# A graph attention kernel on eight cores: trimmed first load, packing ahead of the weights, a buffer filled on VectorE, keys by pairs of quarters, a bank for the product, and new orders

**Profiler page.** The page is one execution under the profiler, slowest core; times in us unless marked ns, Lnnn a source line. Parts: engine busy times, 40 slices in busy tenths (PEclk is TensorE's granted clock), DMA queues, the critical chain, the costliest instruction groups (busy, mean ns, idle before and its releaser), DMA issues.

```text
span 175.6 us, 2328 instructions; the slowest of 8 cores (172.7 to 175.6 us)
## 1 busy us (share of the span) xinstructions
PE 108.5 (62%) x530; PEld 60.8 (35%) x530; DVE 110.3 (63%) x509; ACT 116.2 (66%) x175; POOL 100.1 (57%) x195
## 2 busy tenths in 40 slices
PE   0027751853969457395986537986917877498630
PEld 0011110221533232133542216554704745477420
DVE  0059969987976646885735378688485499416510
ACT  7046744997598696849899919999613744465520
POOL 8996003840704878787858850642787188853410
PEclk9999985599656966758579858699985899759995
DMA  5599999999999999999999999930110011000000
GB/s 172 172 312 320 338 338 334 338 336 328 343 322 347 327 331 317 331 324 320 336 328 336 307 328 349 321 155 6 40 39 9 6 35 46 7 20 21 11 22 26
DMA packets 7766, 38.20 MB, mean 217 GB/s; under 512 B 1647, under 2 KB 2842, under 8 KB 3524
## 3 DMA queue, kind: packets, MB, share of 16 engines
q1 hardware_dynamic: 6440, 35.81, 60.2%
q0 software_dynamic: 1248, 2.17, 5.7%
q10 hardware_dynamic: 60, 0.03, 0.1%
HBM read 37.82 MB, written 0.52 MB: 218 GB/s over the span
## 4 chain that ended last, share of the span: by engine, by line
DVE 23%; POOL 22%; PE 17%; DMA 13%; issue 12%; ACT 7%; SPq 1%; POOLq 0%; DVEq 0%; ACTq 0%
POOL work L616 15%; DMA work<-x,idx 9%; DMA a_sb<-a 4%; PE bank L1280 4%; PE bank L1196 3%; PE bank L1270 3%; POOL root L628 3%; PE bank L1293 2%; DVE edge_half L1055 2%; ACT work L714 2%; DVE V L845 2%; ACT mask_ring L691 2%; DVE top L875 2%; PE bank L1291 1%; DVE bn L964 1%
## 5 line engine op out<-in xcount | busy, mean ns | idle before, releaser
L691 ACT ACTIVATE mask_ring<-adj_ring,neg_half 127x2048 bf16<-127x2048 int32 (+1 forms) x33 | 65.5, 1994 | 18.3 <-DMA adj_ring<-adj 11.6
L616 POOL DMA_INDIRECT work<-x,idx x39 | 41.9, 1075 | 33.2 <-DVE idx L958 23.3
L1196 PE MATMUL bank<-mask_ring,pack_w 128*128 128x512 bf16 x128 | 47.3, 509 | 19.5 <-ACT mask_ring L691 14.3
L1196 PEld LDWEIGHTS bank<-mask_ring,pack_w 128*128 128x128 bf16 x128 | 13.1, 119 | 44.5 <-ACT mask_ring L691 21.7
L714 ACT ACTIVATE work<-work,shift,root 128x128 f32<-128x128 f32 x39 | 16.3, 481 | 11.9 <-POOL shift L630 11.9
L1270 PE MATMUL bank<-xT,w_z 128*128 128x384 f32 (+2 forms) x26 | 15.5, 687 | 8.6 <-ACT xT L723 8.0
L845 DVE MAX8 V<-bank 128x8 f32<-128x64 f32 (+2 forms) x72 | 15.5, 283 | 2.4 <-PE bank L1196 1.8
L964 DVE BATCH_NORM_STATS2 bn<-work 128x6 f32<-128x128 f32 x39 | 8.8, 281 | 12.2 <-DMA work<-x,idx 12.2
L1280 PE MATMUL bank<-diag,work 127*128 127x127 f32 (+2 forms) x78 | 14.2, 328 | 2.8 <-issue 2.7
L1280 PEld LDWEIGHTS bank<-diag,work 127*128 127x128 f32 x78 | 13.2, 243 | 5.1 <-issue 4.3
L976 DVE TENSOR_SCALAR_CACHE_REDUCE work<-bank,s_own 128x384 f32<-128x384 f32 (+2 forms) x13 | 7.9, 611 | 9.0 <-PE bank L1271 9.0
(11 more groups left out here) (162 smaller groups left out, 203.4 us busy)
## 6 DMA issues: line engine op xcount, KB each, us to landing
adj_ring<-adj SPq DMA_DIRECT2D x32, 1024.0 KB, 24.4
adj_ring<-adj_heavy SPq DMA_DIRECT2D x1, 1024.0 KB, 5.6
work<-x,idx POOLq DMA_INDIRECT x39, 7.0
x_own<-x_rows SPq DMA_DIRECT2D x1, 576.0 KB, 18.8
out<-x_own SPq DMA_DIRECT2D x7, 63.5 KB
mask_ring<-cell_no ACTq DMA_DIRECT2D x7, 4.0 KB
w_sb<-w SPq DMA_DIRECT2D x1, 64.0 KB, 5.1
wT<-work SPq DMA_DIRECT2D x4, 1.5 KB
```

The costliest lines, as they stand in the source:

```text
L616: pool.indirect_dma_start(out=G[:, e, :], out_offset=None, in_=x[:, :], in_offset=bass.IndirectOffsetOnAxis(ap=idx[:, e:e + 1], axis=0), b ...
L691: nc.scalar.activation(mask_ring[rows, q % RING, :], adj_ring[rows, q % RING, :], ACT.Sign, bias=neg_half[rows, 0:1]).then_inc(act_mask, 1)
L1196: last = nc.tensor.matmul(bank, pack_w[:, c * (QC // CELLS) + k, :] if t else heavy_w[:, k, :], of_bank(mask_ring[:, q % RING, k * CELLS:( ...
```

**Timings so far.**

| what | value |
|---|---|
| median of 3 runs (lowest, highest) | 179.11 us (177.92, 180.57) |
| the profiled execution's own time | 177.36 us |
| its span on the slowest core (all cores) | 175.6 us (172.7 to 175.6) |
| busy: ScalarE, VectorE, TensorE, GpSimd | 116.2, 110.3, 108.5, 100.1 us |
| mean granted TensorE clock, by core | 0.79 to 0.86 |
| DMA | 38.20 MB, mean 217 GB/s |

**Computes.**

```python
h = relu(layernorm(x))                     # x: 8192 x 128, f32
hW = h @ W                                 # W: 128 x 128; M = 8192
e = leaky_relu((hW @ a_src)[:, None] + (hW @ a_dst)[None, :], 0.2)
valid = (adj > 0) & (hW.sum(axis=1) != 0)[None, :]   # adj: 8192 x 8192, i32
att = softmax(where(valid, e, -1e9), axis=1); att = where(valid, att, 0)
L = valid.sum(axis=1); top = att.max(axis=1)
attention = where(att >= 1e-4, att, 0) * L[:, None]
attention = where((top > 1e-4)[:, None], attention, 0)
x = x + elu(hW + attention @ hW)
```

**Change tried.** The first load leaves out the empty right half of 96 of the 128 partitions, in two DMAs, and a fill on VectorE stands in for it. The loads of W and a move behind the first tile's quarters, and their product from the head of TensorE's table into it. The DMAs of cell numbers are issued after the first mask, not before it. VectorE, not GpSimd, fills the gather's buffer. The host lays adj out anew, so that two quarters make one half of a tile and its keys can be taken after them; packing has two banks, not three, and the product with W has one of its own. `stats` waits for each gathered list, not for a chunk. The count of flags moves ahead of the last ELUs. All five tables of orders are new; their later parts are shown.

```diff
+WIDE = sum(rows * spread for rows, spread in SPREADS if spread > min(spread for _, spread in SPREADS))
...
-HALVES = 3
+HALVES = 2
...
-VECTOR_ORDER = """...
-                  inv 3, keep 3, stats 9, keys 16, keys 17, elu 1, bounds 5, decode 6, stats 10, z 8, rank 7, max 4,
-                  pick 11, inv 4, bounds 6, rank 8, keep 4, elu 2, pick 12, room 0, z 9, stats 11, max 5, elu 3, z 10,
-                  inv 5, keep 5, max 6, stats 12, elu 4, inv 6, keep 6, z 11, max 7, elu 5, inv 7, keep 7, z 12, max
-                  8, elu 6, inv 8, keep 8, flags 0, elu 7, elu 8"""
+VECTOR_ORDER = """...
+                  stats 6, max 0, z 3, pick 8, keys 12, z 4, max 1, z 5, inv 0, keep 0, keys 13, decode 4, stats 7,
+                  inv 1, keys 14, bounds 4, keep 1, rank 5, stats 8, rank 6, z 6, pick 9, max 2, pick 10, keys 15,
+                  decode 5, z 7, max 3, keys 16, bounds 5, stats 9, rank 7, inv 2, keep 2, pick 11, z 8, max 4, stats
+                  10, keys 17, decode 6, inv 3, stats 11, bounds 6, rank 8, elu 0, inv 4, pick 12, keep 3, keep 4, elu
+                  1, z 9, room 0, max 5, z 10, max 6, inv 5, stats 12, elu 2, keep 5, z 11, inv 6, keep 6, elu 3, max
+                  7, inv 7, keep 7, elu 4, z 12, max 8, elu 5, inv 8, keep 8, flags 0, elu 6, count 0, elu 7, elu 8"""
...
-SCALAR_ORDER = """...
-                  mask 6.2, norm 6, turned 5, mask 6.3, exp 1, mask 7.0, turned 6, att 0, mask 7.1, att 1, norm 7, exp
-                  2, mask 7.2, att 2, sums 0, mask 7.3, mask 8.0, att 3, elu 0, norm 8, turned 7, mask 8.1, att 4,
-                  mask 8.2, not 5, not 6, mask 8.3, exp 3, sums 1, elu 1, att 5, norm 9, turned 8, att 6, att 7, not
-                  7, norm 10, exp 4, sums 2, turned 9, elu 2, not 8, turned 10, sums 3, att 8, elu 3, exp 5, sums 4,
-                  norm 11, elu 4, att 9, exp 6, turned 11, norm 12, sums 5, elu 5, att 10, exp 7, turned 12, sums 6,
-                  elu 6, att 11, exp 8, sums 7, elu 7, att 12, sums 8, elu 8"""
+SCALAR_ORDER = """...
+                  6.2, turned 5, mask 6.3, exp 0, exp 1, mask 7.0, norm 6, mask 7.1, turned 6, att 0, mask 7.2, att 1,
+                  norm 7, not 5, mask 7.3, not 6, mask 8.0, turned 7, norm 8, mask 8.1, turned 8, mask 8.2, att 2, exp
+                  2, mask 8.3, not 7, att 3, norm 9, sums 0, att 4, exp 3, exp 4, turned 9, elu 0, sums 1, norm 10,
+                  att 5, turned 10, not 8, att 6, elu 1, norm 11, sums 2, att 7, turned 11, exp 5, sums 3, elu 2, exp
+                  6, att 8, elu 3, norm 12, att 9, exp 7, sums 4, turned 12, att 10, elu 4, sums 5, elu 5, exp 8, sums
+                  6, att 11, elu 6, sums 7, att 12, elu 7, sums 8, elu 8"""
...
-TENSOR_ORDER = """...
-                  pack 7.0, pack 7.1, att 2, sums 0, pack 7.2, bounds 4, att 3, pack 7.3, product 0, turn 7, pack 8.0,
-                  att 4, lists 9, z 7, pack 8.1, lists 10, sums 1, pack 8.2, pack 8.3, product 1, att 5, bounds 5,
-                  turn 8, att 6, z 8, att 7, sums 2, lists 11, turn 9, bounds 6, product 2, turn 10, lists 12, z 9,
-                  sums 3, att 8, product 3, z 10, sums 4, product 4, att 9, turn 11, sums 5, z 11, product 5, att 10,
-                  turn 12, sums 6, z 12, product 6, att 11, sums 7, product 7, att 12, sums 8, product 8"""
+TENSOR_ORDER = """...
+                  7.0, turn 6, att 0, pack 7.1, bounds 4, z 6, att 1, pack 7.2, sums 0, lists 9, att 2, turn 7, lists
+                  10, pack 7.3, pack 8.0, z 7, turn 8, pack 8.1, bounds 5, z 8, pack 8.2, lists 11, att 3, pack 8.3,
+                  att 4, turn 9, product 0, sums 1, z 9, att 5, bounds 6, turn 10, att 6, lists 12, product 1, sums 2,
+                  att 7, turn 11, z 10, sums 3, product 2, att 8, z 11, product 3, sums 4, att 9, turn 12, att 10,
+                  product 4, sums 5, z 12, product 5, sums 6, att 11, product 6, sums 7, att 12, flag 0, product 7,
+                  sums 8, product 8"""
...
-POOL_ORDER = """...
-                root 6, gather 7, gather 8, scale 1, root 7, over 4, scale 2, root 8, clamp 5, clamp 6, over 5,
-                finish 0, gather 9, gather 10, root 9, scale 3, clamp 7, finish 1, over 6, root 10, gather 11, scale
-                4, finish 2, gather 12, root 11, scale 5, finish 3, root 12, finish 4, scale 6, finish 5, scale 7,
-                finish 6, scale 8, finish 7, finish 8"""
+POOL_ORDER = """...
+                gather 8, scale 0, over 4, root 7, clamp 5, clamp 6, scale 1, root 8, gather 9, over 5, gather 10,
+                clamp 7, root 9, scale 2, gather 11, root 10, over 6, scale 3, root 11, finish 0, gather 12, finish
+                1, scale 4, scale 5, root 12, finish 2, scale 6, finish 3, scale 7, finish 4, finish 5, scale 8,
+                finish 6, finish 7, finish 8"""
...
-        sought, xT_ps, z_ps, att_ps, summed = banks[HALVES:8]
+        sought, xT_ps, z_ps, att_ps, summed, product_ps = banks[HALVES:8]
         acc = summed[:, 0:P]
-        y_ps = summed[:, P:2 * P]
+        y_ps = product_ps[:, 0:P]
...
-            sp.dma_start(adj_ring[:, 0, :], adj_heavy).then_inc(adj_in[0], 16)
-            sp.dma_start(w_sb[:, :], w).then_inc(w_in, 16)
-            sp.dma_start(a_sb[:, 0:1], a[D:2 * D, :]).then_inc(w_in, 16)
-            sp.dma_start(a_sb[:, 2:3], a[0:D, :]).then_inc(w_in, 16)
+            sp.dma_start(adj_ring[WIDE:P, 0, :], adj_heavy[WIDE:P, :]).then_inc(adj_in[0], 16)
+            sp.dma_start(adj_ring[0:WIDE, 0, 0:CELLS], adj_heavy[0:WIDE, 0:CELLS]).then_inc(adj_in[0], 16)
...
+                    sp.dma_start(w_sb[:, :], w).then_inc(w_in, 16)
+                    sp.dma_start(a_sb[:, 0:1], a[D:2 * D, :]).then_inc(w_in, 16)
+                    sp.dma_start(a_sb[:, 2:3], a[0:D, :]).then_inc(w_in, 16)
...
-            sp.wait_ge(out_stored, 16 * NTILE)
...
+            pool.iota(ramp, pattern=[[1, D]], base=0, channel_multiplier=0, allow_small_or_imprecise_dtypes=True).then_inc(ramp_ready, 1)
...
-            o.then(pool.memset(worst[:, :], 0.0))
...
-            o.then(pool.iota(G[:, :, :], pattern=[[0, NLIST], [1, D]], base=0, channel_multiplier=0, allow_small_or_imprecise_dtypes=True))
...
                 pool.wait_ge(picked, j + 1)
+                if j == 0:
+                    pool.wait_ge(G_filled, 1)
...
-                        bounds_check=last_node, oob_is_err=False).then_inc(gathered[j], 16)
+                        bounds_check=last_node, oob_is_err=False).then_inc(gathered[e], 16)
...
+            def cell_rows(_):
+                act.wait_ge(pack_ready, PACK_CONSTS)
+                for slot in range(1, RING):
+                    half, second = divmod((slot - 1) % QUARTERS, 2)
+                    numbers = cell_no[2:4, :] if second else cell_no[0:4, half * BANK:(half + 1) * BANK]
+                    last_row = mask_ring[SPARE:P, slot, :].rearrange("p (k c) -> p k c", k=numbers.shape[0])
+                    act.dma_start(last_row, numbers).then_inc(cells_in, 16)
+                    if slot == 1:
+                        act.wait_ge(row_filled, 5)
+                        act.dma_start(pack_w[SPARE:P, :, :], cell_row[:, :, :]).then_inc(cells_in, 16)
             def make_mask(t, c):
                 q = quarter_no(t, c)
                 wait_adj(act, q)
-                rows = slice(0, SPARE if t else P)
+                if t == 0:
+                    nc.scalar.activation(mask_ring[:, 0, 0:CELLS], adj_ring[:, 0, 0:CELLS], ACT.Sign, bias=neg_half[:, 0:1])
+                    act.wait_ge(bare_ready, 1)
+                    nc.scalar.activation(mask_ring[WIDE:P, 0, CELLS:], adj_ring[WIDE:P, 0, CELLS:], ACT.Sign,
+                                         bias=neg_half[WIDE:P, 0:1]).then_inc(act_mask, 1)
+                    return
...
-                dve.wait_ge(packed_ready, quarter_no(t, QUARTERS - 1 if t else 0) + 1)
+                dve.wait_ge(packed_ready, quarter_no(t, 2 * bk + 1 if t else 0) + 1)
...
-                dve.wait_ge(gathered[j], 16 * count)
                 for e in range(e0, e0 + count):
+                    dve.wait_ge(gathered[e], 16)
...
+            for p0 in range(0, WIDE, 32):
+                last = nc.vector.memset(mask_ring[p0:p0 + 32, 0, CELLS:], -1.0)
+            last.then_inc(bare_ready, 1)
...
+            dve.wait_ge(ramp_ready, 1)
+            nc.vector.tensor_copy(G[:, :, :], ramp.unsqueeze(1).to_broadcast([P, NLIST, D])).then_inc(G_filled, 1)
...
+            def count_flags(_):
+                dve.wait_ge(flagT_ready, 1)
+                o.then(nc.vector.tensor_reduce(f_counted[:, :], flag_ps, AX, ALU.add))
+                o.settle()
+                nc.vector.tensor_copy(f_count[:, :], f_counted[:, :]).then_inc(flags_ready, 1)
...
+                if t == 0:
+                    for bk in range(2):
+                        bank = packed[bk][:, :].rearrange("p (a c) -> p a c", a=2)
```

(140 more changed lines are left out.)

80 lines of the change are left out of this document (21 added, 59 removed).

**Estimate beforehand.** Bound by the stream of adj and the tail behind its last quarter. Gains of 5 to 8, 1.2 and about 1 us, against some 2 us of cost, gave 6.5 net, rounded to 8: 179.1 - 8 = 171 us, range 165.0 to 178.0.

**After the run.** New time over old: 0.944, so faster.

The changed kernel takes 169.05 us (168.69 to 169.74, 4 runs), against 178.94 us before: a ratio of 0.944, with a 95% interval of 0.937 to 0.952. The forecast was 171.0 us, 165 to 178.

What follows compares the result with a forecast made beforehand.

Steps and rivals of the forecast that it cites:

- The tail's order: From last keys to last pick: z 8 and picks 11 and 9 move ahead, taking 5 to 8 us off 14.2 us.
- The shorter first load: Stream of adj: the load trimmed by 0.39 MB brings about 1.2 us at 306 GB/s, which reaches the end.
- The head: Kernel start: first keys come some 6 us sooner, but the stream still decides when tile 8 is there.
- Count of flags and last store: Kernel end: the count of flags and the last store, overlapped, gain about 1 us.
- Keys by halves: Keys taken per half tile: the 6.5 us net gain is rounded up to 8 us for them.
- Postponed att and sums: Behind the last masks: att 2 to 4 and two sums move there, costing some 2 us of ScalarE and TensorE work.
- the rival of 184 us: Postponed work piles up on ScalarE, ring stalls with two packing banks, tail grows 5 us: 184 us; slower given 0.09.

**Why the prediction came out right in its time, and where its steps failed.**

The forecast of 171.0 us lay 2 us above the measured 169.05 us. Its main cause was only half of the true one, and several of its terms were off.

**The main cause.** The gain is that of new orders and an own PSUM bank for the product with W together. With all of the change but the bank (and three stages moved, worth 1.6 us in the medians) the kernel took 179.0 us, as before; with all but the orders 174.52 us; with neither of the two 176.02 us. Where sums and product share a bank, the sums of a tile must wait for VectorE's ELU of the tile before. With the new orders and the shared bank TensorE waited 15.9 us for it from 118 us on, in 8 waits (core 0); with the new orders and the own bank never; with the orders of before and the shared bank 0.4 us, as there the ELUs stand early enough. The other parts of the change (shorter first load, head, filled buffer, new layout of adj) bring about 2.7 us together (178.75 to 176.02 us); no run took them apart.

**The tail's order: right in size, but not by order alone, and this is the step that failed.** The forecast took 5 to 8 us off the 14.2 us from the last keys to the last pick, since z 8 and two picks move ahead, and carried this straight to the end. By the mean of the eight cores the change has 7.7 us there instead of 14.0, 6.3 us less. But with the product in the bank of the sums and the same order of z 8 and these picks it was 12.2 us, only 1.8 us less, and from the last pick to the last ELU it was 32.9 us instead of 26.5, so nothing was left. The first of TensorE's 8 waits, 4.4 us ahead of the sums of tile 1, held up the bounds of the last group, and VectorE waited 4.69 us for them. The forecast had no term for the own bank and did not speak of the wait, which the full difference of the two kernels shows (two waits moved from `sums` to `product`).

**The shorter first load, 1.2 us: about right for the stream, too low for what came of it.** By the mean of the eight cores the last data of adj arrive 0.7 us sooner (116.3 us instead of 117.0, from the DMA packets), but the last mask starts 3.0 us sooner (118.6 instead of 121.6) and the last keys end 4.2 us sooner. This comes with the other parts of the change and not with the orders: with all but the orders the last mask starts at 118.7 us, with the orders alone at 121.5 us. Which part does it stays open.

**The head: right in size.** The first keys come 6.4 us sooner on core 0 (6 forecast). That nothing of it reaches the end but the stream's 1.2 us is not shown; the last mask, sooner by more than the stream's data, speaks against it.

**Count of flags and last store, 1 us of gain: wrong in sign.** The flags now stand ahead of elu 6 and wait 3.66 us for z's row from a DMA that stands among the stores; put behind the last ELU they give 1.9 us back (167.19 us). And the last store does not overlap: the last three tiles are finished within 4 us and stored at 3.0 us each, so the end came 7.2 us after the last finish by the mean of the eight cores, not 5.4 us as before.

**Keys by halves, by rounding up: not seen.** With the keys of both halves taken together the kernel took 169.2 us. The terms before the rounding add up to 6.7 us with the middle of 5 to 8 us, not 6.5 us, so that 1.3 us were left for the keys; so small a gain is within the spread of these runs.

**Postponed att and sums, 2 us of cost, and the rival of 184 us: not seen.** From 118 us on ScalarE is busy for 27.15 us instead of 28.03, and TensorE for 33.16 instead of 36.34 (core 0). The stream with two packing banks does not stall: its share is 0.90 against 0.93 in 90 to 118 us, and it ends no later. The danger of that rival is real by another way: in the kernel before, the new orders alone took 182.43 us, with TensorE waiting 16.9 us for ELUs ahead of the sums.

**The number, in good part by luck.** By the mean of the eight cores the span is 9.7 us shorter, where the forecast had 8: 4.2 us at the last keys (1.2 forecast), 6.3 us from there to the last pick (6.5), 1.0 us from the pick to the last ELU (none), and 1.8 us lost at the end (1 gained). The forecast's 2 us of cost did not show, nor did the 1.3 us for keys. So the forecast gave 6 us too little at the last keys, behind the last pick and by its cost, and about 4 us too much for the end and the keys, and these errors nearly cancelled.

**What to carry to other kernels.**

Ask of every stage that an order brings forward what it still waits for, and what waits behind it: here the new order of the tail took 1.8 us off the way to the last pick and added 6.4 us behind it, until sums and product no longer shared a bank; then it took 6.3 us off. Measure orders and mechanisms in all four combinations, as each alone may mislead (-4 us and +4 us here, -10 us together). Compare such stretches over all cores: the slowest core of one kernel against another core of the next made the last pick look equally early in both. And look at the row count of the last stores: 128 rows instead of 127 brought 6.2 us, more than half as much as the whole change.
